# Routing tokens to eight experts: row scatters replaced by an inverse list made of one-hot products

**Profiler page.** The page is one execution under the profiler, slowest core; times in us unless marked ns, Lnnn a source line. Parts: engine busy times, 40 slices in busy tenths (PEclk is TensorE's granted clock), DMA queues, the critical chain, the costliest instruction groups (busy, mean ns, idle before and its releaser), DMA issues.

```text
span 2758.4 us, 47065 instructions
## 1 busy us (share of the span) xinstructions
PE 2254.9 (82%) x12468; PEld 1855.9 (67%) x12485; DVE 1798.2 (65%) x6067; ACT 1282.6 (46%) x3812; POOL 1132.9 (41%) x1159
## 2 busy tenths in 40 slices
PE   4789848878878788778888888441999999999998
PEld 2566636556656556666656665431999999999997
DVE  8677747777777677777777777653555555555553
ACT  7666645555555555555555555441222222222222
POOL 0000056666666666666666663355122222221112
PEclk8899957887888887778888878555999999999999
DMA  2344224444443344433334335563122222222221
GB/s 81 108 122 138 97 81 110 107 109 111 112 107 107 103 114 110 110 109 107 109 109 113 105 99 53 177 208 134 30 35 36 35 36 35 34 36 36 36 36 28
DMA packets 148308, 245.62 MB, mean 89 GB/s; under 512 B 27873, under 2 KB 107618, under 8 KB 147286
## 3 DMA queue, kind: packets, MB, share of 16 engines
q0 software_dynamic: 62352, 142.72, 22.6%
q1 hardware_dynamic: 85702, 99.93, 12.2%
HBM read 182.39 MB, written 60.15 MB: 88 GB/s over the span
## 4 chain that ended last, share of the span: by engine, by line
PE 53%; issue 16%; DVE 16%; another core or an unknown queue 7%; DVEq 4%; ACT 3%; DMA 1%; POOL 1%; SPq 0%; ACTq 0%; POOLq 0%
PE psum L1703 19%; PE psum L1189 10%; PE psum L1736 10%; DVE arena L1288 3%; PE psum L515 3%; DVEq L1307 3%; PE psum L1180 2%; PE psum L1197 2%; PE psum L494 1%; DVE arena L1332 1%; DVE arena L1299 1%; DVE arena L1362 1%; ACT arena L586 1%; DVE arena L1271 1%
## 5 line engine op out<-in xcount | busy, mean ns | idle before, releaser
L1140 POOL DMA_INDIRECT arena<-table,arena x878 | 847.1, 965 | 508.1 <-issue 233.1
L1189 PE MATMUL psum<-arena 128*128 128x257 f32 x1756 | 667.4, 502 | 236.0 <-issue 115.3
L1189 PEld LDWEIGHTS psum<-arena 128*128 128x128 f32 x1756 | 354.5, 235 | 449.3 <-issue 349.6
L1288 DVE SCALAR_TENSOR_TENSOR arena<-arena,psum 128x257 f32 x878 | 421.2, 480 | 245.8 <-remote 147.8
L1703 PE MATMUL psum<-arena 128*128 128x128 f32 x4620 | 551.6, 275 | 0.6 <-ACT arena L1758 0.6
L1703 PEld LDWEIGHTS psum<-arena 128*128 128x128 f32 x4620 | 542.0, 192 | 6.7 <-issue 0.9
L1840 POOL DMA_INDIRECT out<-arena x105 | 163.2, 1555 | 666.6 <-ACT arena L1765 617.0
L1216 ACT ACTIVATE arena<-arena 128x128 f32<-128x128 bf16 x880 | 280.9, 390 | 114.5 <-DVE arena L1302 78.0
L1736 PE MATMUL psum<-arena 128*128 x1260 | 290.5, 379 | 0.8 <-ACT arena L1765 0.8
L1229 ACT ACTIVATE arena<-arena 128x128 f32<-128x128 bf16 x880 | 281.2, 391 | 7.1
L1180 PEld LDWEIGHTS psum<-arena 128*128 128x128 f32 x1760 | 257.6, 218 | 26.6 <-issue 20.4
(11 more groups left out here) (338 smaller groups left out, 3008.8 us busy)
## 6 DMA issues: line engine op xcount, KB each, us to landing
mix_inputs<-arena SPq DMA_DIRECT2D x147, 128.0 KB
arena<-table,arena POOLq DMA_INDIRECT x878
arena<-expert_in SPq DMA_DIRECT2D x105, 129.0 KB
arena<-in_x SPq DMA_DIRECT2D x98, 128.0 KB
arena<-mix_inputs SPq DMA_DIRECT2D x49, 256.0 KB
arena<-in_w SPq DMA_DIRECT2D x6, 1364.0 KB
out<-arena SPq DMA_DIRECT2D x50, 128.0 KB
table<-arena SPq DMA_DIRECT2D x49, 129.0 KB
```

The costliest lines, as they stand in the source:

```text
L1140: pool.indirect_dma_start(rows_in[j][:, q * TW:(q + 1) * TW], None, table_d[:, :], bass.IndirectOffsetOnAxis(ap=col_all[:, t:t + 1], axis=0))\
L1189: mm(psum[4 + q][:, 0:C + 1], weight[b][:, q * P:(q + 1) * P], rows_in[g][:, q * TW:q * TW + C + 1], start=True, stop=True).then_inc(S("pr ...
L1288: v.scalar_tensor_tensor(here, here, alpha[(j - 5) % RING][:, q:q + 1], psum[4 + q][:, 0:C + 1], ALU.mult, ALU.add).then_inc(S("acc_done"), 1)
```

**Old kernel.**

- time, median of 3 runs: 2761.16 us (2757.12 to 2763.62)
- profiled execution: own time: 2760.14 us
- profiled execution: span: 2758.4 us
- busy: TensorE, VectorE, ScalarE, GpSimd: 82%, 65%, 46%, 41%
- mean granted clock of TensorE: 0.858
- GpSimd's scatters of rows (L1663): 98, 97.3 us busy, 993 ns each
- GpSimd's indirect adds to the output (L1840): 105, 163.2 us busy, 1555 ns each
- first product of the experts (L1703): at 1929.35 us
- one tile of the expert stage in steady state (1945.89 to 1953.62 us): 7.73 us

**Reference program.**

```python
def _L0_ffn_ref(x, router_w, w1, w2, w3):       # x: 6250 x 256, already normalised; TOP_K = 2, N_EXPERTS = 8, H = 682
    logits = flat @ router_w.T
    probs = jax.nn.softmax(logits, axis=-1)
    topk_probs, topk_idx = jax.lax.top_k(probs, TOP_K)
    topk_probs = topk_probs / (jnp.sum(topk_probs, axis=-1, keepdims=True) + 1e-09)
    onehot = jax.nn.one_hot(topk_idx, N_EXPERTS, dtype=flat.dtype)
    gates = jnp.einsum('nk,nke->ne', topk_probs, onehot)
    h1 = jnp.einsum('nc,ehc->neh', flat, w1)
    h3 = jnp.einsum('nc,ehc->neh', flat, w3)
    h = jax.nn.silu(h1) * h3
    y = jnp.einsum('neh,ech->nec', h, w2)
    return jnp.einsum('ne,nec->nc', gates, y)
...
x = x + _L0_ffn_ref(_layernorm(x, axis=-1)[None], ...)
```

**Patch.** The normalised rows go to a DRAM tensor in token order by plain DMAs, two tiles each. Choosing, counting and placing are done once, for all 49 tiles, after the last tile's logits. A slot number is split in a tile (its number over 128) and a lane (the rest). For each of the 98 pairs of token tile and choice, GpSimd makes the one-hot of the tile (128 x 105), VectorE the one-hot of the lane times the token's number (128 x 128), and TensorE adds up the products of both in one PSUM tile: it then holds, for each slot, the token's number (empty slots zero, second choices with 6272 added). The expert stage gathers each slot tile's rows and its gates with indirect DMAs of GpSimd. The gates are turned by TensorE and written to DRAM in pair order. The last weights are loaded later in the stage than before.

```diff
-        xs_d = dram("expert_in", [NE * REGION + P, TW], F32)
+        xn_d = dram("normalised", [NT * P + 1, C], F32)
+        gate_d = dram("gates", [PAIRS * P + 1, 1], F32)
...
 # route_sync
+            def store_rows(t, n):
+                sp.wait_ge(S("xn2_ready"), t + n)
+                sp.dma_start(xn_rows[:, t:t + n, :], acc_tiles[:, t:t + n, 0:C]).then_inc(S("xn_out" if t < LEFT else "xn_left"), 16)
...
+                if i % 2 == 1 and i >= 3:
+                    store_rows(i - 3, 2)
-                q, r = divmod(i, 5)
-                if r == 4 and q < 4:
+                q, r = divmod(i - LEFT, 2)
+                if r == 0 and 0 <= q < 4:
                     width = LATE * 4 * F // 4
...
-                if r == 4 and 4 <= q < 4 + W2_EARLY:
-                    weights(q - 4)
+            for e in range(W2_EARLY):
+                weights(e)
...
 # route_tensor
+            for t in range(NT):
+                n = LAST_LANES if t == NFULL else P
+                r = t % HOT_RING
+                pe.wait_ge(S("hot_by_vector"), after("hot_by_vector", t + 1))
+                pe.wait_ge(S("hot_by_pool"), after("hot_by_pool", t + 1))
+                for k in range(2):
+                    last = mm(psum[5][:, 0:MT], lane_hot[r][0:n, k * P:(k + 1) * P], tile_hot[r][0:n, k * MT:(k + 1) * MT],
+                              start=(t == 0 and k == 0), stop=(t == NT - 1 and k == 1))
+                last.then_inc(S("hot_used"), 1)
...
 # route_vector
-            def choose(b):
+            def choose():
...
+            def one_hots(t):
+                r = t % HOT_RING
+                if t >= HOT_RING:
+                    dve.wait_ge(S("hot_used"), after("hot_used", t - HOT_RING + 1))
+                for k in range(2):
+                    q = k * NT + t
+                    last = v.tensor_scalar(lane_hot[r][:, k * P:(k + 1) * P], iota[:, :], lane_of[:, q:q + 1], token[:, q:q + 1],
+                                           ALU.is_equal, ALU.mult)
+                last.then_inc(S("hot_by_vector"), 1)
...
-        def dispatch_pool(pool):
-            def send(b, k):
-                for i in range(b * RB, (b + 1) * RB):
...
-                    pool.indirect_dma_start(xs_d[:, :], to, acc[0:n, i * TW:(i + 1) * TW], None).then_inc(S(name), 16)
...
+        def route_pool(pool):
...
+            for t in range(NT):
+                r = t % HOT_RING
+                if t >= HOT_RING:
+                    pool.wait_ge(S("hot_used"), after("hot_used", t - HOT_RING + 1))
+                for k in range(2):
+                    q = PAIRS + k * NT + t
+                    last = nc.gpsimd.tensor_scalar(tile_hot[r][:, k * MT:(k + 1) * MT], iota[:, 0:MT], place[:, q:q + 1], None, ALU.is_equal)
+                last.then_inc(S("hot_by_pool"), 1)
+            pool.wait_ge(S("xn_out"), after("xn_out", 16 * (LEFT // 2)))
+            pool.wait_ge(S("xn_left"), after("xn_left", 16 * len(range(LEFT, NT, 2))))
+            pool.wait_ge(S("sources_ready"), after("sources_ready", 1))
+            expert_rows(pool, 0)
+
+        def expert_rows(pool, i):
+            if i > 1:
+                pool.wait_ge(S("xs_turned"), after("xs_turned", i - 1))
+            pool.indirect_dma_start(xs[i % 2][:, :], None, xn_d[:, :], bass.IndirectOffsetOnAxis(ap=from_i[:, i:i + 1], axis=0))\
+                .then_inc(S(f"xs_in{i % 2}"), 16)
+
+        def expert_gates(pool, i):
+            pool.indirect_dma_start(slot_gate[i % 4][:, :], None, gate_d[:, :], bass.IndirectOffsetOnAxis(ap=value_i[:, i:i + 1], axis=0))\
+                .then_inc(S(f"gate_in{i % 4}"), 16)
...
 # experts_pool
+            def add(i):
                 pool.wait_ge(S("yo_ready"), after("yo_ready", i + 1))
...
+            for i in range(MT):
+                if i + 2 < MT:
+                    expert_rows(pool, i + 2)
+                if i > 0:
+                    add(i - 1)
+                if i + 2 < MT:
+                    expert_gates(pool, i + 2)
+            add(MT - 1)
```

More of the change, by code:

```diff
@@ L54 @@
 MT = 105
-REGION = 50 * P
-RB = 7
+PAIRS = 2 * NT
+LEFT = 40
+HOT_RING = 10
 SLOPE = 0.01
@@ L104, in build @@
         small = take(4, 64)
-        gate = take(4, 2 * NT)
-        pos_i = take(4, 2 * NT, I32)
+        gate = take(4, PAIRS)
         et_i, row_i = take(4, P, I32), take(4, P, I32)
-        zero_i = take(4, NE, I32)
         router = take(4, 2 * NE)
-        token_i = take(4, NT, I32)
-        spare_i, spare = take(4, 1, I32), take(4, 1)
         ohb, prod = arena[:, R1:R1 + GT], arena[:, R1 + GT:R1 + 2 * GT]
@@ L164, in build @@
         again["x2_out6"], again["x2_out7"] = ("q2t_out0", 16 * len(range(0, NT, 3))), ("q2t_out1", 16 * len(range(1, NT, 3)))
-        again["xs_in1"] = ("q2t_out2", 16 * len(range(2, NT, 3)))
-        again["w2_in"], again["tails_in"] = ("weights_in", 16 * 11), ("edges_in", 96)
+        again["w2_in"] = ("weights_in", 16 * 11)
+        for new, old_ in (("names_ready", "iota_ready"), ("gates_turned", "consts_ready"), ("gates_lifted", "pool_lanes"),
+                          ("counts_added", "folded"), ("experts_turned", "ones_ready"), ("exps_ready", "zeros_ready"),
+                          ("exponents_ready", "spread_ready"), ("counts_ready", "hist_sums"), ("tiles_counted", "first_ready"),
+                          ("gates_ready", "rows_ready"), ("sources_ready", "edges_cleared"), ("places_ready", "pool_filled")):
+            again[new] = (old_, 1)
+        again["gates_out"] = ("edges_in", 96)
+        for new, old_ in (("hot_by_vector", "a12_ready"), ("hot_by_pool", "q2_ready"), ("hot_used", "k2_ready")):
+            again[new] = (old_, NT)
+        again["xn_out"], again["xn_left"] = ("x_in8", 80), ("q2t_out2", 16 * len(range(2, NT, 3)))
         for new, old_ in (("y_done", "h_done"), ("yo_ready", "h_taken"), ("gate_done", "qk_done"),
@@ L274, in build @@
         eps2 = take(4, 1)
[L275 to L285, removed]
+        nidx = take(4, NE)
+        lane_ends, lane_count = take(4, NE + 1), take(4, NE)
         offset = take(4, NE)
-        zsum, den2 = take(4, RB), take(4, RB)
-        pos_f = take(4, 2 * RB)
         etile_i = take(4, NE, I32)
-        etile, eend, estep = take(4, NE), take(4, NE), take(4, NE)
+        etile, eend, estart = take(4, NE), take(4, NE), take(4, NE)
+        passed, et_lane = take(4, NE), take(4, 1)
+        token_i, token = take(4, PAIRS, I32), take(4, PAIRS)
+        spare_i, spare = take(4, 1, I32), take(4, 1)
+        from_i, value_i = take(4, P, I32), take(4, P, I32)
+        gate_t = take(4, P)
+        slot_gate = [take(4, 1) for _ in range(4)]
         restart(1)
[L293 to L296, removed]
+        xs = [take(1, C) for _ in range(2)]
         xst = [take(1, C) for _ in range(2)]
+        before_experts = at[1]
+        top = take(1, PAIRS)
+        hit, masked2 = take(1, NT * NE), take(1, NT * NE)
+        best = take(1, NT)
+        below = take(1, NT * NE + NT)
+        chosen, ranks = take(1, NE * PAIRS), take(1, NE * PAIRS)
+        pos_f, pos_i = take(1, PAIRS), take(1, PAIRS, I32)
+        place_i, place = take(1, 2 * PAIRS, I32), take(1, 2 * PAIRS)
+        zsum, den2 = take(1, NT), take(1, NT)
+        twice, empty = take(1, MT), take(1, MT)
+        lane_hot = [take(1, 2 * P) for _ in range(HOT_RING)]
+        tile_hot = [take(1, 2 * MT) for _ in range(HOT_RING)]
+        assert at[1] <= R1 + LEFT * TW
+        at[1] = before_experts
         sig = [take(1, FC * P) for _ in range(2)]
@@ L1446, in route_sync @@
                 weights(e)
[L1447 to L1451, removed]
+            sp.wait_ge(S("gates_lifted"), after("gates_lifted", 1))
+            sp.dma_start(gate_d[1:PAIRS * P + 1, :].rearrange("(q p) o -> q (p o)", p=P), gate_t[0:PAIRS, :]).then_inc(S("gates_out"), 16)
         def route_tensor(pe):
@@ L1465, in route @@
             def route(t):
-                b, r = divmod(t, RB)
                 pe.wait_ge(S("xn2t_ready"), after("xn2t_ready", t + 1))
-                if r == 0 and b > 1:
-                    pe.wait_ge(S("counts_ready"), b - 1)
                 for c in range(2):
-                    last = mm(psum[4 + b % 2][:, r * NE:(r + 1) * NE], xn2t[t % 2][:, c * P:(c + 1) * P],
+                    last = mm(psum[4][:, t * NE:(t + 1) * NE], xn2t[t % 2][:, c * P:(c + 1) * P],
                               router[:, c * NE:(c + 1) * NE], start=(c == 0), stop=(c == 1))
@@ L1473, in route @@
                 last.then_inc(S("logits_done"), 1)
[L1475 to L1483, removed]
+            for i in range(1, NT + 2):
+                if i - 1 < NT:
@@ L1484, in route_tensor @@
                     turn(i - 1)
-                if 0 <= i - 2 < NT:
+                if 0 <= i - 2:
                     route(i - 2)
[L1487 to L1491, removed]
+            pe.wait_ge(S("counts_ready"), after("counts_ready", 1))
+            mm(psum[6][:, 0:NE], ones[:, :], lane_count[:, :], start=True, stop=True)
@@ new lines, in route_tensor @@
```

(171 more changed lines are left out.)

73 lines of the change are left out of this document (13 added, 60 removed).

**After the run.** New time over old: 0.9843, so faster.

| | before | after |
|---|---|---|
| time, median | 2762.39 us (4 runs, 2757.12 to 2768.58) | 2719.41 us (4 runs, 2715.41 to 2722.42) |
| span of the profiled execution | 2758.4 us | 2713.7 us |
| first tile's addition to last tile's logits ("the loop") | 1728.7 to 1877.8: 149.1 us | 1731.4 to 1803.2: 71.8 us |
| last logits to the experts' first product ("the tail") | 51.6 us | 80.9 us |
| experts' first product to the end | 829.0 us | 829.6 us |

The ratio of after to before is 0.9843, 95% interval [0.9817, 0.9868]: 43 us faster. The spans differ by 44.7 us, and the three stretches of the routing and expert stages account for -77.3 + 29.3 + 0.6 = -47.4 us; the loop began 2.7 us later. So the whole gain is made in the loop, and over a third of it is given back in the tail.

A forecast was written before the change was run, and what follows sets the result against it. The prediction took TensorE at half clock, about 2.3 us a tile, to bound the new loop; 46 us less there and 24 us more in the tail gave -22 us, forecast 2741 us, 8 in 10 between 2708 and 2775.

The forecast's parts named there:

- the length of the new loop: Loop over 49 tiles: TensorE at half clock needs about 2.3 us a tile, body about 112 us, 46 less.
- four stalls in the chain of waits: Routing loop: waits of 12.84, 11.55, 10.93 and 7.56 us, taken for next-tile loads held behind scatters; 43 us go.
- the 46 us that it forecast for scatters and rounds together: Routing loop: the stalls and seven rounds of choosing go, so the body falls by 46 us to about 112 us.
- The tail: Between loop and experts: a new serial tail of 67 us replaces a scatter tail of 43 us, 24 us more.
- Choosing over all tiles: Serial tail: choosing over 49 tiles at once, an estimated 7 us.
- counts and places: Serial tail: counts and places take 10 us.
- names, barrier and first gather: End of the serial tail: these add 8 us.
- The one-hots and their products: Serial tail: 98 GpSimd one-hots at 0.43 us are 42 us, about what 98 TensorE products cost at 0.46 us.
- the stretch from 1900 to 1920 us: Routing end of the kernel before: TensorE does nothing and only scatters run; the scatter tail of 43 us goes.
- Expert stage: Experts: stays at 7.73 us a tile, bound by TensorE; 2 us allowed for a slower start.
- The other side: Tail: GpSimd's compare takes over 1 us, 98 take 100 us without overlap, kernel 2795 us; chance of slower 0.17.

**Why the prediction was too small.**

**The outcome and its cause.** The change makes the kernel 43 us faster (2762.39 to 2719.41 us, ratio 0.9843, interval [0.9817, 0.9868]). The cause is the loop over the 49 tiles (first addition to last logits), which fell from 149.1 to 71.8 us, for two main reasons that were each put back alone into the new kernel: 56 indirect scatters lengthen the loop by 42 us, six rounds of choosing by 34 us, both together by 71.8 us. A third is the place of the weights: loaded in the loop as before, they alone lengthen it by 21 us. These costs don't all add, as with scatters and rounds put back and the weights still late the loop is already 143.6 us. The serial tail behind the loop gives 29 us back (80.9 against 51.6 us).

**The step that failed: the length of the new loop.** The prediction forecast 2741 us, 20 us less than before, with the loop at about 112 us, because "TensorE at half clock still needs about 2.3 us for a tile (2 x 0.46 + 4 x 0.34)". It came to 71.8 us: 40 us of error. The whole forecast missed by only 22 us, as the tail, 14 us longer than forecast, hid a part of it. The terms were durations of single records, and these overlap: while 104 of TensorE's instructions, about 17 tiles' worth, fill 20.00 us of busy time at the same half clock, a tile costs 1.15 us. The traces stated this all along: before, TensorE was busy only 70.55 us of the loop's 149.1 us, and 2.3 us for each of 49 tiles would have been 112 us. So TensorE did not bound the loop of the kernel before. In the kernel after it does for a start, at 1.17 us a tile up to 1755 us; from there the chain that ended last runs mostly through loads of the next tiles, as these of its pieces show (start us, length us):

```profile
1741.14 0.65 PE psum L1477 x4
1744.66 0.65 PE psum L1477 x4
1757.45 3.92 DMA arena<-mix_inputs
1765.60 3.15 DMA out<-arena
1768.76 3.41 DMA arena<-mix_inputs
1776.72 4.82 DMA arena<-mix_inputs
1785.84 3.40 DMA arena<-mix_inputs
1790.07 6.34 DMA arena<-mix_inputs
```

The DMA engines move 280 GB/s there at a busy share of 0.89. Loading 3.9 MB more inside the loop and 2.8 MB earlier in it made it 21 us longer, and 7.4 MB more by plain stores 24 us longer.

**Scatters stall the loop: the size was near, the reason wrong.** The prediction took four stalls in the chain of waits, 43 us, for loads held back behind the scatters. They went, and 56 of the scatters put back bring 42 us. That the two figures meet is in part luck: one of the four stalls (7.56 us, from 1891.27 us) lies behind the loop, and the kernel before had 69 scatters in it. And no load was late: with the scatters back, VectorE waited 0.2 us for loads, while ScalarE waited 44.8 us, 12 times, to take tiles that TensorE had turned by the profile's times. One was turned at 1768.17 us, TensorE's semaphore signal for it was recorded at 1769.86 us, and ScalarE started 0.02 us later; in the kernel after the signal comes at most 14 ns behind the turn. The amount of data hardly matters: scatters two columns wide instead of 258 give a loop of 112.7 us against 113.8 us. Plain stores of the full width, from the same engine and with as many packets (2688), give 96.0 us and no such stall. So it is the indirect scatter as such. The Trainium skill (DMA: Bandwidth & Descriptors, "SWDGE vs HWDGE vs iDMA") says that GpSimd computes the descriptors of its transfers in software and writes them to rings in SBUF. The Trainium skill (Perfetto Trace Analysis, "DMA Instruction — SWDGE (GPSIMD)") says that the recorded end is that of making the descriptors; the trace agrees, with 975 ns for a narrow and 990 ns for a wide scatter. A plain store took GpSimd 541 ns. Whether this making, or the scattered rows, holds up the other engines was not shown.

**The rounds of choosing.** The prediction named them as removed from the loop, but the 46 us that it forecast for scatters and rounds together were hardly more than the stalls, since the assumed bound of TensorE swallowed the rest. Six rounds put back alone cost 34 us, by 31 us more work of VectorE. The moved weights had no term in the prediction.

**The tail.** Forecast 67 us, measured 80.9. Choosing over all tiles took 7.7 us (forecast 7), counts and places 9.5 us (10), names, barrier and first gather 5.8 us (8). The one-hots and their products took 57.9 us, not 42. GpSimd's compare took 595 ns in the mean against the 430 taken from a tiny copy, and a product on TensorE 0.56 us against 0.46, as each has two records; both engines were busy for over 55 of the 57.9 us. GpSimd sets the pace: its pairs of compares follow each other without a gap, and TensorE starts on a pair about 0.12 us after GpSimd has finished it (for one, 1857.32 us after 1857.20 us), while VectorE's half had been ready for over 9 us. So the term that was too small is GpSimd's compare. The prediction also read the stretch from 1900 to 1920 us of the kernel before as scatters alone; VectorE was busy there for 6.45 us, mostly with tables for which the last seven scatters waited. The change removes both, so the forecast didn't suffer from it.

**Expert stage.** Forecast unchanged, with 2 us for a slower start; it took 829.6 us against 829.0, although GpSimd now issues three indirect transfers a tile. A tile stays at 7.73 us.

**The other side** (a compare of over 1 us, and a kernel at 2795 us, or 2799 us by the prediction's own terms) did not come: the compare was slower than forecast, but at 595 ns far from that.

**What to carry to other kernels.**

Before an engine's rows are summed to a bound, divide its busy time in the stretch by the number of tiles: durations of matmuls that follow each other overlap, and here the sum was twice the truth. Indirect scatters issued beside a chain of short hand-overs between engines can cost far more than their bytes; look for idle time that ends on no engine, and try the same transfer two columns wide and as a plain store. Work taken out of a pipelined loop and done once behind it is paid in full there, so move bytes the other way, into a tail that leaves the DMA engines idle.

**What the runs showed of the hardware.**

While GpSimd issued indirect scatters of 128 rows, one about every 1.27 us, ScalarE sat idle before a tile turned by TensorE for up to 8.0 us with rows of 8 bytes and up to 6.7 us with rows of 1032 bytes. Plain stores of the same tiles brought no such wait. The expert stage, with three indirect transfers of GpSimd for each 7.73 us, shows none either. The gather stage, where GpSimd issues one indirect gather after another, does: VectorE waits there in the same way before it reads TensorE's products. In the kernel before, from 1000 to 1700 us (us in total, times, longest):

```profile
DVE arena L1288 <- remote: 75.4, 35, 3.0
DVE arena L1324 <- remote: 34.4, 18, 3.6
```

No run changed that stage, so its cause there is not shown.

TensorE's granted clock stayed at 0.50 (1.2 GHz) from 1740 to 1880 us in the kernel after, although its records fill 20.00 of 20 us in two of these stretches; it rose only with the experts' products, to 1.00 (2.4 GHz) from 1900 us on; the 0.75 is the mean of a stretch with both levels:

```profile
1740.00:1760.00 20.00, 20.00 (x104) 20.00 (x104) 18.70 (x88) 17.93 (x52) 0.00 (x0) 0.50 0.90 280
...
1840.00:1860.00 20.00, 20.00 (x72) 16.23 (x72) 10.56 (x36) 0.00 (x0) 20.00 (x37) 0.50 0.00 0
...
1880.00:1900.00 20.00, 16.60 (x109) 15.93 (x110) 11.17 (x18) 5.24 (x13) 8.28 (x7) 0.75 0.09 28
1900.00:1920.00 20.00, 20.00 (x159) 19.34 (x158) 9.55 (x19) 6.29 (x15) 10.37 (x9) 1.00 0.23 34
```
